# Scores from row tiles instead of stacked copies, a new order of the first feed-forward steps, and up1's low part and the last gate's root on GpSimd

## The chip, the cores and the metric

The kernel runs on all 8 cores of one Trainium2 chip. Each core works on its own, without collectives. The metric is device time in microseconds (us) of the slowest core; three runs of the kernel before gave a median of 198.36 us (198.0 to 198.76).

## The reference

One pre-norm transformer layer on `x` of 4 x 1024 x 512, float32:

```python
x = x + attn(layernorm(x))          # linear attention with decay, 16 heads of 32
x = x + ffn(layernorm(x))           # gated, 1408 wide

# attn, in blocks of m tokens:
q, k = silu(q), silu(k)
o    = (q * q_decay) @ kv + ((q @ k.T) * diag_decay) @ v
kv   = block_decay * kv + (k * k_decay).T @ v
o    = u * o * rsqrt(mean(o * o) + eps);  out = o @ W_out.T

# ffn: weights are -1, 0 or 1, with a scale for each output
h   = silu((x @ gate_w.T) * gate_s) * ((x @ up_w.T) * up_s)
out = (h @ down_w.T) * down_s
```

## The kernel before

**Tiling.** A core owns 512 tokens (half of one sequence): four tiles of 128. It also reads the 512 tokens ahead of them (zeros for a first half) and makes from them only the state with which its own attention starts (the prefix). Attention runs in blocks of 128 tokens, `c` = 0 to 3.

**Two parts.** Every float32 operand of a large matmul is split into a float16 high part and a float16 low part, after scaling by powers of two, and a product is three matmuls (`TERMS`: high by high, high by low, low by high). ScalarE writes the high part from the raw float32 (`high`, L754), VectorE the low part as raw times scale minus high (`low`, L1110 and for the down weights L1107). Before `high` can run, the squares of a weight are summed (`square`, L771 on ScalarE), added over partitions by TensorE (`norms`) and turned into scales by a chain of small VectorE operations (`powers`, `gate_up_scales`).

**Looks.** A low part that is all zero need not be multiplied. For each piece of a feed-forward weight (`gate0` to `gate2`, `up0` to `up2`, `down0` to `down2`) a *look* takes the largest magnitude of its low part, on VectorE (`look`, L1133) or on ScalarE (L797, for the pieces in `ACT_LOOKS`). TensorE adds these over partitions (`look(i)`, L579), VectorE turns the sum into a flag (`read_look(i)`, L1139), and TensorE loads the flag into a register and branches (`either_way`) between code with two terms (exact) and with three. With the reference's weights the exact code runs.

**Stages on TensorE.** Prefix projections and state; own keys and queries (`ko`, `qo`, features by tokens); values (`vo`) and gates (`u`) by tokens; the four attention blocks with `from_state`, `scores`, `from_chunk`, `new_state`; the output projection `wo`; 22 feed-forward steps; the down projection in three pieces. `STEPS` is an explicit order: 8 chunks of the hidden width for the first 256 tokens, the same 8 for the last 256, then the last 3 for each. In step `k` TensorE makes gate and up in one PSUM bank (`gate_up`, L564), ScalarE takes silu of the gate half (L990), VectorE multiplies (the stt at L1360, which frees the bank), ScalarE copies the high part (`hidden_high`, L754) and VectorE subtracts (`hidden_low`, L1352).

**Scores before.** `scores(c)` is one matmul a head, K = 96: high, low and high of the key's 32 features stacked over partitions against high, high and low of the query. The stacks are made by 24 DMAs within SBUF on the SP queue (`stack`, L334), 12 from `k_parts` and 12 from `q_parts`; the loads of `gate1` and `up1` stand behind them in that queue, and TensorE waits for both stacks before `scores(0)`.

**Order.** Each engine's instructions are one list, written by hand; what runs at which step stands in tables: `FFN_SQUARES`, `FFN_HIGHS`, `FFN_LOWS` (step to weight pieces, for ScalarE's squares, its high parts and VectorE's low parts), `LOOK_AT` (after which step TensorE does `look(i)`), `LOOK_READ_AT` (before which step's multiply VectorE reads it), `ACT_LOOKS_AT`, and `GT_AT`, `GT_SPLIT_AT`, `WO_AT`, `RES_AT`, `X2_AT`: the steps at which the last attention tile's transposes (`gt`), their split, the last output projection `wo(3)`, its residual with the normalisation of tiles 2 and 3, and those tiles' transposes (`x2`) are inserted. `look(1)` (over `gate1`, `up1`) stands inside `wo(3)`, behind 8 of its 12 matmuls; the branch it decides stands before step 4. `look(2)` (over `gate2`, `up2`) decides the branch before step 16. PSUM banks are claimed in a ring, so a claim waits for the reader of the bank's last use.

**GpSimd before.** It makes `k0`'s low part (a multiplication, L1432, and a subtraction, L1411), decayed keys and queries, half of the low parts of the scores (`p_low`, L1411), the state's decay (L1402), and the reciprocal root of attention's blocks 0 to 2 (`gates`, L1488 to L1494); block 3's root is on VectorE, interleaved with `gate_up_scales(2)`.

Of the kernel before, what the change touches and what calls it, by code (L numbers as in the profile page):

```python
# [144 lines left out]
def build_program(nc, x_own, x_pre, w_in, w_down_s, small_in, out):  # L145

    OUT_TILES = [(t, 0, D) for t in range(NT - 1)] + [(NT - 1, i * D // 2, (i + 1) * D // 2) for i in range(2)]
    with ExitStack() as ctx:
# [49 lines left out]
        kd, k_parts, gt = parts(tmp, 0, [NT, D]), parts(tmp, 0, [HG, TOK]), parts(tmp, 0, [DC, TOK])  # L198
        q_parts = parts(gate_region, PIECE, [HG, TOK])
        v_pre = parts(stacks, 0, [NT, D])  # L200
        k_stack, q_stack = parts(stacks, 0, [H, TOK])
# [114 lines left out]
        def _(sp):  # L316
# [12 lines left out]
            def stack(src, dst, order, done, low):  # L329

                sp.wait_ge(low, HG)
                for r, s in enumerate(order):
                    for j in range(HPG):
                        sp.dma_start(dst.rearrange("p (g j) t -> p g j t", j=HPG)[r * DH:(r + 1) * DH, :, j, :],  # L334
                                     src[s][j * DH:(j + 1) * DH, :, :]).then_inc(done, 16)
# [1218 lines left out]
```

## Time and profile before

| | |
|---|---|
| median of three runs | 198.36 us (198.0 to 198.76) |
| the profiled execution | 199.06 us |
| its span on the slowest core | 197.2 us (cores: 193.6 to 197.2) |
| granted TensorE clock, mean of a core | 0.973 to 0.993 |
| busy on the slowest core | TensorE 89%, VectorE 79%, ScalarE 68%, GpSimd 25% |
| instructions on it | 3725 |

The span runs from the first to the last instruction of a core; the rest of the execution's time, 1.86 us, lies around it. All stages are read on core 0, the slowest.

### The profile page before, as it was taken

The page shows a single profiled execution, that of the slowest core. Times are in us where ns is not written, and L with a number is a line of the kernel's source. Part 1 is how long each engine was busy: PE and PEld are TensorE (multiplying, and loading weights), DVE is VectorE, ACT ScalarE, POOL GpSimd, SP SyncE. Part 2 cuts the span into 40 slices and gives each one's busy share as a digit, 9 for nine tenths or more (in the row PEclk, how much of TensorE's full clock was granted, in tenths as well). Part 3 has the DMA queues.
Part 4 walks back from the last instruction along what each step waited for, and adds up shares of the span by engine and source line. Part 5 has one row for each costly group of instructions (what it writes and reads, how often), then busy time and mean ns, then how long its engine had stood idle before and what let it go on. Part 6 is the DMA issues. An engine that isn't in the chain of part 4 may idle for free.

```text
span 197.2 us, 3725 instructions; the slowest of 8 cores (193.6 to 197.2 us)
## 1 busy us (share of the span) xinstructions
PE 176.3 (89%) x1352; PEld 117.7 (60%) x1352; DVE 155.0 (79%) x360; ACT 133.7 (68%) x261; POOL 49.6 (25%) x65
## 2 busy tenths in 40 slices
PE   7959898999999997998889999969999799888970
PEld 7953444755444554775775557627989689353640
DVE  2589789978993988988988989998689686992090
ACT  4699798897999466699968668995584696500000
POOL 2024040899002515763588500000000000000000
PEclk9999999999999999999978999987999999999996
DMA  4999805004156777993011056205000000000032
GB/s 103 289 263 378 251 3 213 3 0 150 66 213 148 171 168 159 282 333 130 12 44 55 0 191 239 105 3 216 2 0 3 0 3 3 0 3 0 3 125 94
DMA packets 8582, 21.83 MB, mean 111 GB/s; under 512 B 1008, under 2 KB 4336, under 8 KB 7408
## 3 DMA queue, kind: packets, MB, share of 16 engines
q1 hardware_dynamic: 8416, 21.50, 35.0%
q8 instruction: 16, 0.26, 0.6%
q10 hardware_dynamic: 144, 0.02, 0.1%
q14 instruction: 6, 0.05, 0.1%
HBM read 17.32 MB, written 1.05 MB: 93 GB/s over the span
## 4 chain that ended last, share of the span: by engine, by line
DVE 32%; ACT 23%; PE 20%; DMA 8%; issue 8%; SPq 4%; POOL 2%; ACTq 0%; DVEq 0%; POOLq 0%
DVE kvq_up L1110 5%; DMA raw<-w_k 4%; DMA raw<-w_gate 4%; SPq L334 4%; PE main L434 4%; PE main L564 3%; DVE kd_region L1360 3%; DVE stacks L1107 3%; PE sc_ps L720 3%; ACT gate_region L771 3%; ACT kvq_up L771 2%; PE main L720 2%; ACT att_h L754 2%; ACT stacks L754 2%; PE sc_ps L564 2%
## 5 line engine op out<-in xcount | busy, mean ns | idle before, releaser
L471 PE MATMUL main<-xto_region,kvq_up 128*128 128x512 f16 x84 | 18.4, 379 | 0.0
L564 PE MATMUL main<-pre_v,gate_region 128*128 128x256 f16 x88 | 14.1, 285 | 1.8 <-issue 1.8
L754 ACT ACTIVATE att_h<-kd_region 128x256 f16<-128x256 f32 x22 | 9.0, 410 | 7.4 <-DVE kd_region L1360 7.0
L471 PEld LDWEIGHTS main<-xto_region,kvq_up 128*128 128x128 f16 x84 | 8.2, 100 | 9.4
L564 PE MATMUL main<-pre_v,kvq_up 128*128 128x256 f16 x88 | 13.9, 282 | 0.0
L1411 POOL TENSOR_TENSOR tmp<-kd_region,tmp 128x512 f16<-128x512 f32 x7 | 9.5, 1357 | 15.4 <-DVE xb L1063 8.1
L1110 DVE SCALAR_TENSOR_TENSOR kvq_up<-raw,w_scale,kvq_up 128x2048 f16<-128x2048 f32 (+2 forms) x7 | 12.0, 1728 | 1.7 <-ACT kvq_up L754 1.7
L564 PE MATMUL sc_ps<-pre_v,kvq_up 128*128 128x256 f16 x88 | 13.2, 273 | 0.0
L564 PE MATMUL sc_ps<-pre_v,gate_region 128*128 128x256 f16 x88 | 13.2, 272 | 0.0
L771 ACT ACTIVATE kvq_up<-raw 128x512 bf16<-128x512 f32 (+2 forms) x14 | 11.2, 798 | 1.6 <-DMA raw<-w_k 1.6
L720 PE MATMUL main<-stacks,att_h 128*128 128x512 f16 x44 | 10.0, 379 | 1.8 <-DVE att_h L1352 0.9
L598 PE MATMUL sc_ps<-ones 128*128 128x128 f32 x70 | 10.5, 321 | 1.1 <-DVE ones L1218 1.1
L564 PEld LDWEIGHTS main<-pre_v,gate_region 128*128 128x128 f16 x88 | 8.6, 103 | 4.4 <-issue 2.1
L434 PE MATMUL main<-kvq_up,xto_region 128*128 128x512 f16 x48 | 11.0, 379 | 0.0
L598 PEld LDWEIGHTS sc_ps<-ones 128*128 128x128 f32 x70 | 10.2, 236 | 1.1 <-DVE ones L1218 1.1
L754 ACT ACTIVATE kvq_up<-raw,w_scale 128x1024 f16<-128x1024 f32 (+2 forms) x8 | 10.5, 1352 | 0.1
L720 PE MATMUL sc_ps<-stacks,att_h 128*128 128x256 f16 (+1 forms) x66 | 10.3, 308 | 0.0
L564 PEld LDWEIGHTS main<-pre_v,kvq_up 128*128 128x128 f16 x88 | 9.0, 102 | 1.4
L434 PE MATMUL main<-wo_region,tmp 128*128 128x512 f16 x36 | 9.5, 408 | 0.0
L1352 DVE TENSOR_TENSOR att_h<-kd_region,att_h 128x256 f16<-128x256 f32 x22 | 9.1, 415 | 0.2 <-ACT att_h L754 0.2
L564 PEld LDWEIGHTS sc_ps<-pre_v,kvq_up 128*128 128x128 f16 x88 | 8.6, 98 | 1.0
L564 PEld LDWEIGHTS sc_ps<-pre_v,gate_region 128*128 128x128 f16 x88 | 8.6, 99 | 1.0
(228 smaller groups left out, 448.6 us busy)
## 6 DMA issues: line engine op xcount, KB each, us to landing
raw<-w_gate SPq DMA_DIRECT2D x2, 1024.0 KB, 6.6
raw<-w_up SPq DMA_DIRECT2D x2, 1024.0 KB, 8.3
stacks<-tmp SPq DMA_DIRECT2D x12, 128.0 KB, 2.3
stacks<-gate_region SPq DMA_DIRECT2D x12, 128.0 KB, 2.3
xa<-x_pre SPq DMA_DIRECT2D x2, 512.0 KB, 7.5
raw<-w_v SPq DMA_DIRECT2D x2, 512.0 KB, 10.7
xb<-x_own SPq DMA_DIRECT2D x1, 1024.0 KB, 14.0
raw<-w_q SPq DMA_DIRECT2D x1, 1024.0 KB, 16.1
```

The lines of the kernel that those rows point to most:

```text
L334: sp.dma_start(dst.rearrange("p (g j) t -> p g j t", j=HPG)[r * DH:(r + 1) * DH, :, j, :], src[s][j * DH:(j + 1) * DH, :, :]).then_inc(don ...
L434: last = nc.tensor.matmul(ps[:], a[s][:, c, tile(t)], weight(m, w, c), start=(n == 0 and c == 0 and w == 0), stop=(n == len(passes) - 1 an ...
L471: last = nc.tensor.matmul(ps[:], weight(m, s, c)[:, g * P:(g + 1) * P], a[w][:, c, :], start=(c == 0 and n == 0), stop=(c == DC - 1 and n ...
L564: last = nc.tensor.matmul(ps[:, i * HALF:(i + 1) * HALF], weight(m, w, c)[:, cc * P:(cc + 1) * P], x2t[part][:, cc, tok], start=(part == 0 ...
L598: nc.tensor.matmul(score[HPG - 1][:, 0:P], ones[:], ones[:], start=True, stop=True)
L720: last = nc.tensor.matmul(ps[:, a:b], h_t[s][:, c, tile(t)], weight("down", w, c)[:, a:b], start=(c == 0 and n == 0), stop=(c == FC - 1 an ...
L754: copy = lambda dst, src, **k: nc.scalar.activation(dst, src, ACT.Copy, **k)
L771: last = nc.scalar.activation(flat[p][1][:, cols].bitcast(BF16), raw_of(n)[:, cols], ACT.Square, accum_out=ss[:, g, col:col + 1], scale=un ...
L1107: last = stt(flat[p][1][:, cols], raw_of(n)[:, cols], sc_dn[:, b0 + b:b0 + b + 1], flat[p][0][:, cols], ALU.mult, ALU.subtract)
L1110: last = stt(flat[p][1], raw_of(n), w_scale[:, g, scale_no(p):scale_no(p) + 1], flat[p][0], ALU.mult, ALU.subtract)
L1352: tt(h_t[1][:, c, tok], h32[:, k % 2, :], h_t[0][:, c, tok], ALU.subtract).then_inc(h_lo, 1)
L1411: sub = lambda out_, a, b: nc.gpsimd.tensor_tensor(out_, a, b, ALU.subtract)
```

## The change

- **Scores.** The stacks and their 24 DMAs are gone. `scores(c)` multiplies `k_parts` by `q_parts` directly, K = 32, three terms a head in turn: 48 matmuls instead of 16, four neighbours on four row groups and four PSUM banks. `k_parts` and `q_parts` move into the region that held the stacks. The loads of `gate1` and `up1` no longer stand behind the stacks. `scores(0)` is issued ahead of `u(0)`.
- **Around scores(0).** VectorE weighs block 0's scores ahead of the third own decayed key (`kd_own_made(2)`), and ScalarE makes their high parts ahead of `u_out(0)` and `kd_high(NT + 2)`.
- **GpSimd.** At its end it multiplies raw `up1` by its scale in place (2048 columns), subtracts the high part in two halves of 1024 and does block 3's root between them. VectorE does neither any more.
- **First steps.** `gt` and its split come one step earlier, VectorE's part of the split and `gate1`'s low part ahead of step 0; `up1`'s look is after step 1 instead of 3, `look(1)` is read before step 2's multiply instead of step 3's. Squares, high and low parts of `down0`, `down2`, `gate2` and `up2` come later; `gate_up_scales(2)` is interleaved with the normalisation at step 3.
- **look(2)** moves from step 13 to 14 on TensorE, and its reading from before step 14's multiply to before step 15's.
- **End.** ScalarE does the looks of `down1` and `down2`; the last branch has its two sides swapped.

```diff
-GT_AT, WO_AT, RES_AT, X2_AT = 2, 3, 3, 6
-GT_SPLIT_AT = 1
+GT_AT, WO_AT, RES_AT, X2_AT = 1, 3, 3, 6
+GT_SPLIT_AT = 0
...
-FFN_SQUARES = {0: ("down0",), 3: ("down2",), 8: ("down1",)}
-FFN_HIGHS = {2: ("gate2",), 3: ("up2",), 13: ("down0",), 15: ("down1",), 17: ("down2",)}
+FFN_SQUARES = {3: ("down0",), 7: ("down2",), 8: ("down1",)}
+FFN_HIGHS = {6: ("gate2",), 9: ("up2",), 13: ("down0",), 15: ("down1",), 17: ("down2",)}
...
-LOOK_AT, LOOK_READ_AT = {13: 2, 20: 3}, {3: 1, 14: 2, 19: 3}
-FFN_LOWS = {1: ("up1",), 7: ("gate2",), 9: ("up2",), 15: ("down0",)}
-ACT_LOOKS = ("gate0", "up0", "gate1", "up1")
-ACT_LOOKS_AT = {0: "gate1", 3: "up1"}
+LOOK_AT, LOOK_READ_AT = {14: 2, 20: 3}, {2: 1, 15: 2, 19: 3}
+FFN_LOWS = {8: ("gate2",), 11: ("up2",), 15: ("down0",)}
+ACT_LOOKS = ("gate0", "up0", "gate1", "up1", "down1", "down2")
+ACT_LOOKS_AT = {0: "gate1", 1: "up1"}
+POOL_LOWS = ("k0", "up1")
...
-            sp.wait_ge(pe["stp"], 1)
-            stack(k_parts, k_stack, (0, 1, 0), k_stacked, k_lo)
-            stack(q_parts, q_stack, (0, 0, 1), q_stacked, q_lo)
             load("gate1")
             load("up1")
...
-                for h in range(H):
-                    g, j = divmod(h, HPG)
-                    last = nc.tensor.matmul(score[j][:, g * C:(g + 1) * C], k_stack[0:3 * DH, h, tile(c)],
-                                            q_stack[0:3 * DH, h, tile(c)], start=True, stop=True, skip_group_check=True)
+                for g in range(HG):
+                    for s, w in TERMS:
+                        for j in range(HPG):
+                            rows = slice(j * DH, (j + 1) * DH)
+                            last = nc.tensor.matmul(score[j][:, g * C:(g + 1) * C], k_parts[s][rows, g, tile(c)], q_parts[w][rows, g, tile(c)],
+                                                    start=(g == 0 and (s, w) == TERMS[0]), stop=(s, w) == TERMS[-1], skip_group_check=True,
+                                                    tile_position=(j * DH, 0))
...
-                with te.If(some == 0):
-                    exact()
+                first, second = (exact, general) if i < len(LOOKS) - 1 else (general, exact)
+                with te.If(some == 0 if first is exact else some != 0):
+                    first()
...
             token_major("vo", xto, 2, "v")
+            scores(0)
             weights_ready(te, "u")
             token_major("u", xto, 0, "u")
             k_transposes(2)
-            scores(0)
...
             v_high("vo", v_own, 2, NT + 2)
+            p_high(0, 0)
+            p_high(0, 1)
             u_out(0)
             kd_high(NT + 2)
-            p_high(0, 0)
-            p_high(0, 1)
             v_high("vo", v_own, 3, NT + 3)
...
             v_low("vo", v_own, 2, NT + 2)
-            kd_own_made(2)
             weigh(0, 0)
             weigh(0, 1)
+            kd_own_made(2)
...
+            residual(2)
+            gated(3)
             low("gate1")
-            in_turn(gates(3), gate_up_scales(2))
-            gated(3)
-            residual(2)
-
+            x_low("gt", gt, 3, g_hi, 3, 1.0, bank_of["gt", 3])
...
-                    in_turn(layer_norm(x2, xn2, 2, 2, xn2_ready, True))
+                    in_turn(layer_norm(x2, xn2, 2, 2, xn2_ready, True), gate_up_scales(2))
...
             low("down1")
-            look("down1")
             low("down2")
             read_look(4)
-            look("down2")
             read_look(5)
...
+            n = PIECE_NO["up1"]
+            scaled, hi, lo = raw_of(n), *flat["up1"]
+            pool.wait_ge(w_hi, n + 1)
+            link(nc.gpsimd.tensor_scalar(scaled, scaled, w_scale[:, GROUP_OF["up1"], 1:2], 1.0, ALU.mult, ALU.mult))
+            sub(lo[:, 0:2 * D], scaled[:, 0:2 * D], hi[:, 0:2 * D])
+            gates(NT - 1)
+            sub(lo[:, 2 * D:4 * D], scaled[:, 2 * D:4 * D], hi[:, 2 * D:4 * D]).then_inc(pool_low["up1"], 1)
```

## Rows read from the trace of the kernel before

**Rows 1.** The page's first part: busy us, share of the span, instructions.
```profile
PE 176.3 (89%) x1352; PEld 117.7 (60%) x1352; DVE 155.0 (79%) x360; ACT 133.7 (68%) x261; POOL 49.6 (25%) x65
```

**Rows 2.** Timeline of TensorE: start, length, line, operation [idle before <- releaser].
```profile
78.31 1.05 PE L508 MATMUL sc_ps<-stacks 96*128 96x128 f16 x16 [1.35 <-issue]
...
82.47 1.11 PE L519 MATMUL main<-state,xb 128*128 128x128 f32 x8
...
86.90 1.36 PE L536 MATMUL main<-pre_v,att_h 128*128 128x32 f16 x48
...
118.76 0.60 PE L564 MATMUL main<-pre_v,gate_region 128*128 128x256 f16 x4 [0.20 <-issue]
...
127.20 1.89 PE L434 MATMUL main<-wo_region,tmp 128*128 128x512 f16 x8
...
130.67 0.60 PE L579 MATMUL main<-low_max,ones 128*128 128x1 f32 x4 [1.58 <-ACT junk L797]
...
157.66 0.60 PE L564 MATMUL main<-pre_v,gate_region 128*128 128x256 f16 x4 [1.23 <-issue]
...
175.61 0.38 PE L579 MATMUL sc_ps<-low_max,ones 128*128 128x1 f32 x2 [0.91 <-DVE low_max L1133]
...
178.59 3.61 PE L720 MATMUL main<-stacks,att_h 128*128 128x512 f16 x16 [0.83 <-issue]
```

**Rows 3.** Windows: stretch, busy of PE, PEld, DVE, ACT, POOL; PEclk, DMA, GB/s.
```profile
132.00:136.00 4.00, 3.64 (x20) 2.54 (x20) 3.55 (x16) 2.77 (x6) 0.00 (x0) 0.57 0.58 213
141.10:149.40 8.30, 8.30 (x79) 7.46 (x78) 6.84 (x10) 6.16 (x18) 0.00 (x0) 1.00 0.01 2
```

**Rows 4.** Timeline of GpSimd.
```profile
13.42 1.12 POOL L1432 TENSOR_SCALAR att_h<-raw,w_scale 128x1024 f32<-128x1024 f32 x1 [11.79 <-DVE w_scale L1090]
14.66 2.13 POOL L1411 TENSOR_TENSOR kvq_up<-att_h,kvq_up 128x1024 f16<-128x1024 f32 x1
...
83.63 2.55 POOL L1411 TENSOR_TENSOR att_h<-gate_region,att_h 128x1024 f16<-128x1024 f32 x1 [0.53 <-ACT att_h L754]
...
91.65 0.27 POOL L1488 TENSOR_SCALAR rms<-ss_o,sc_out 128x1 f32<-128x1 f32 x1 [4.48 <-ACT main L845]
...
95.02 0.26 POOL L1494 TENSOR_SCALAR rms<-rms,sc_out 128x1 f32<-128x1 f32 x1
...
109.25 2.13 POOL L1411 TENSOR_TENSOR att_h<-gate_region,att_h 128x1024 f16<-128x1024 f32 x1
```

**Rows 5.** Timeline of VectorE.
```profile
15.53 1.28 DVE L1058 TENSOR_SCALAR ln_y<-mv 128x2 f32<-128x2 f32 x1
...
79.52 0.68 DVE L1151 TENSOR_TENSOR kd_region<-main,k_decay 128x512 f32<-128x512 f32 x1
...
113.64 0.17 DVE L1058 TENSOR_SCALAR ln_y<-mv 128x2 f32<-128x2 f32 x1
...
132.20 0.75 DVE L1206 SCALAR_TENSOR_TENSOR xa<-main,sc_out,xa 128x512 f32<-128x512 f32 x1
...
139.88 0.48 DVE L1360 SCALAR_TENSOR_TENSOR kd_region<-sc_ps,sc_up,kd_region 128x256 f32<-128x256 f32 x1 [0.93 <-ACT kd_region L990]
...
156.48 0.15 DVE L1139 TENSOR_SCALAR lossy<-main 128x1 int32<-128x1 f32 x1
158.60 0.48 DVE L1360 SCALAR_TENSOR_TENSOR kd_region<-main,sc_up,kd_region 128x256 f32<-128x256 f32 x1 [1.98 <-ACT kd_region L990]
```

**Rows 6.** Timeline of ScalarE.
```profile
77.79 0.59 ACT L754 ACTIVATE u_sb<-main 128x512 f32<-128x512 f32 x1
...
82.49 1.06 ACT L754 ACTIVATE att_h<-gate_region 128x1024 f16<-128x1024 f32 x1
...
127.66 1.56 ACT L754 ACTIVATE gate_region<-raw,w_scale 128x1536 f16<-128x1536 f32 x1
...
130.97 0.71 ACT L771 ACTIVATE stacks<-raw,unit 128x512 bf16<-128x512 f32 x1
...
155.67 2.54 ACT L754 ACTIVATE stacks<-wu_region,sc_dn 128x512 f16<-128x512 f32 x4
```

More of the change, by code:

```diff
@@ L180, in build_program @@
         tmp = sb("tmp", [DC * TOK])
-        stacks = sb("stacks", [H * TOK])
+        stacks = sb("stacks", [3 * PIECE])
         att_h = sb("att_h", [FC * TOK])
@@ L197, in build_program @@
         v_own, x2t = parts(pre_v, 0, [NT, D]), parts(pre_v, 0, [DC, TOK])
[L198 to L201, printed above, removed]
+        kd, gt = parts(tmp, 0, [NT, D]), parts(tmp, 0, [DC, TOK])
+        v_pre, q_parts, k_parts = parts(stacks, 0, [NT, D]), parts(stacks, PIECE, [HG, TOK]), parts(stacks, 2 * PIECE, [HG, TOK])
         k_t, q_t = xa, xb
@@ L265, in build_program @@
         squares = sem("squares")
-        w_hi, w_lo, k0_low = sem("w_hi"), sem("w_lo"), sem("k0_low")
+        w_hi, w_lo, pool_low = sem("w_hi"), sem("w_lo"), {p: sem(f"{p}_low") for p in POOL_LOWS}
         looked, act_looked = sem("looked"), sem("act_looked")
@@ L308, in low_done @@
         def low_done(piece):
-            return (k0_low, 1) if piece == "k0" else (w_lo, PIECE_NO[piece])
+            if piece in POOL_LOWS:
+                return pool_low[piece], 1
+            return w_lo, PIECE_NO[piece] + 1 - sum(PIECE_NO[p] < PIECE_NO[piece] for p in POOL_LOWS)
         block = ctx.enter_context(nc.Block())
@@ L327, in rows @@
                 return x[t0 * C:(t0 + n) * C, :].rearrange("(t p) f -> p t f", p=P)
[L329 to L335, printed above, removed]
             sp.dma_start(xa[:, 0:2, :], rows(x_pre, 0, 2)).then_inc(xp_loaded[0], 16)
@@ L496, in scores @@
                 if c == 0:
-                    te.wait_ge(k_stacked, STACK_DMAS)
-                    te.wait_ge(q_stacked, STACK_DMAS)
+                    te.wait_ge(k_lo, HG)
+                    te.wait_ge(q_lo, HG)
                     te.wait_ge(state_ready, 1)
@@ L592, in either_way @@
                 with te.Else():
-                    general()
+                    second()
             def keep_warm(n):
@@ L796, in look @@
                     act.wait_ge(act_looked, ACT_LOOKS.index(p))
-                nc.scalar.activation(junk[:], flat[p][1].bitcast(I32), ACT.Abs, accum_out=low_max[:, i, n:n + 1]).then_inc(act_looked, 1)
+                nc.scalar.activation(junk[:, 0:PIECES[PIECE_NO[p]][3] * D // 2], flat[p][1].bitcast(I32), ACT.Abs,
+                                     accum_out=low_max[:, i, n:n + 1]).then_inc(act_looked, 1)
             def x_high(kind, dst, t, done, scale, ps):
@@ L926, in _ @@
             high("up0")
-            act.wait_ge(k_stacked, STACK_DMAS)
             kd_high(NT)
@@ L991, in _ @@
                                      scale=sc_gate[:, c:c + 1]).then_inc(silu_done, 1)
+                if k == GT_SPLIT_AT:
+                    x_high("gt", gt, 3, g_hi, 1.0, bank_of["gt", 3])
                 if k in ACT_LOOKS_AT:
                     look(ACT_LOOKS_AT[k])
-                if k == GT_SPLIT_AT:
-                    x_high("gt", gt, 3, g_hi, 1.0, bank_of["gt", 3])
                 if k >= 1:
@@ L1005, in _ @@
             hidden_high(2 * FC - 1)
+            look("down1")
+            look("down2")
         @block.vector
@@ L1187, in kv_add @@
                 last.then_inc(freed["st"], 1)
-            def gates(c):
-                dve.wait_ge(freed["o"], c + 1)
-                vv, t, y, r = (rms[:, k, c:c + 1] for k in range(4))
-                yield from linked(ts(vv, ss_o[:, c:c + 1], SIGMA2, RMS_EPS, ALU.mult, ALU.add))
-                yield from rsqrt(y, t, vv)
-                ts(r, y, SIGMA_R, None, ALU.mult).then_inc(r_ready, 1)
             def gated(c):
```

9 lines of the change are left out of this document (2 added, 7 removed).

## The prediction

> **What bounds the kernel now.** I read the page's busy shares first, then the chain of waits for TensorE, then TensorE's timeline at each of its stops, the clock by windows, and last the other three engines around those stops. The shares say that TensorE is the fullest engine, 89%, with VectorE at 79% [rows 1]: no single engine is the bound everywhere, so a change is worth what it does to the wait that ends last in each stage. The reader should see five stops of TensorE [rows 2]: 1.35 us ahead of `scores(0)`, for the stacks of the SP queue; 1.58 ahead of `look(1)`, for ScalarE's look at `up1`; 1.23 ahead of step 16, for the reading of `look(2)`; 0.91 and 0.83 in the down projection, for looks on VectorE. Behind the second, the granted clock has a mean of 0.57 over 4 us [rows 3]: part of it at the 1.2 GHz level, which loses 4 x 0.43 = 1.7 us. The change is aimed at four of these stops. The question is which engine sets the time once they are gone.
>
> **1. Scores without stacks: +0.9.** The 24 DMA issues and their waits go, and with them the 1.35 us stop; the loads of `gate1` and `up1` leave SP's queue earlier, and I count nothing for that, since ScalarE's list stands ahead of their use. What replaces the stop is a new order on ScalarE. `u_out(0)` ran at 77.79, long before anyone needed it [rows 6]; now it stands behind both `p_high(0)`, which wait for VectorE's weighing. VectorE is busy until its third decayed key at 79.52, and the weighing gains only that operation's place, 0.7 us [rows 5]. So the second `p_high(0)`, which ended at 82.49 + 1.06 = 83.55 [rows 6], now ends at about 82.9, and `u_out(0)` 0.6 later, 83.5. `from_state(0)` claims the bank that this copy frees; it ran at 82.47 [rows 2] and can't now before that: +1.0. The decayed key's copy stands behind `u_out(0)`, GpSimd's subtraction behind that, and in GpSimd's queue behind it the state's decay and `p_low(0)`, which started at 83.63 [rows 4]; `from_chunk(0)` waits for it.
> The 48 matmuls are not in the trace. The nearest row is another 48 short ones, `from_chunk`'s, 1.36 us against 1.05 for today's 16 [rows 2]: +0.3 a block. Of 1.3 us I keep +0.9, since the later blocks end in a wait for ScalarE rather than for the scores. Bounds: +0.6 if the 48 take no longer than the 16; +3.0 if each costs what one of the 16 does, 48 x 1.05 / 16 = 3.15 us.
> The Trainium skill, "TensorE: Matmul & The Clock Gate", Part 3 (packing small matmuls), has four row tiles run at once, at a measured 3.07 times; by it the 48 would take about 0.9 us and the whole sum be some 0.4 lower, an estimate that no row here shows.
>
> **2. up1's low part and the last root on GpSimd: +2.1.** VectorE is rid of a 2048-wide low part and of the root. But GpSimd starts on this when its last `p_low` ends, 109.25 + 2.13 = 111.4 [rows 4], and its multiplication (twice `k0`'s 1.12, for twice the columns) and first subtraction (2.13, `k0`'s columns) then lie on 111.4 to 115.8. That is where VectorE normalises tiles 0 and 1, a chain of small operations from 113.64 on [rows 5], for which TensorE waits at once. Rows show what such company costs: the same operation of the chain takes 0.17 us alone and took 1.28 at 15.53, where it ended with GpSimd's subtraction of 14.66 to 16.79 [rows 4, 5]. One of the chain's eleven operations meets the subtraction's start and waits for its end: +2.1. Bounds: 0, if the chain slips ahead; +2.6, if the multiplication (1.12 for half the columns [rows 4]) holds it too.
> The Trainium skill, "SBUF — State Buffer", the section on its two separate sides, says that any GpSimd operation holds the port pair it shares with VectorE for the whole instruction, which would make the multiplication hold the chain as well and the sum about 0.5 higher. No row shows a one-input operation doing it.
> The root itself, 95.02 + 0.26 - 91.65 = 3.6 us in GpSimd's form [rows 4], ends well before `gated(3)` has its turn; the second subtraction ends before ScalarE asks for it. Both cost nothing while low(`gate1`) and the residuals keep VectorE busy; without that cover the root would cost 1 to 2.
>
> **3. Steps 0 to 4: -0.8.** Call F the start of step 0, 118.76 [rows 2]; after 1 and 2 it is 3.0 later. From F to `wo(3)` TensorE took 127.20 - 118.76 = 8.4. Now `up1`'s look is ready in time, so `look(1)` follows eight of the twelve matmuls (1.9) at F + 10.3 and is read at F + 10.5, ahead of step 2's multiply; VectorE then does two multiplies (0.48) and two subtractions (taken as long) before `residual(3)`: F + 12.4, against 132.20 - 118.76 = 13.4 [rows 5], -1.0. I add 0.2 for the scales interleaved with the normalisation. TensorE gains more here, 1.6 us of stop and 1.7 of clock, but from here on it runs ahead of VectorE, and the next point, the flag of `look(2)`, comes from VectorE.
>
> **4. Steps 6 to 12: +2.2.** ScalarE's high parts of `gate2` and `up2` (1.56 each) and the squares of `down2` (3 x 0.7) come now at steps 6, 9 and 7: 1.6 + 1.6 + 2.1 = 5.2 us [rows 6]. In that stretch, 141.1 to 149.4, ScalarE was idle for 8.3 - 6.2 = 2.1 us [rows 3]. VectorE's multiplies of steps 8 to 10 therefore wait 3.1 us more for silu. The 0.93 that VectorE waited for step 6 [rows 5] goes, since TensorE is ahead: net +2.2. Bounds: 0 and +3.1.
>
> **5. The reading of look(2): +3.1.** It stood at 156.48, ahead of step 14's multiply; TensorE's step 16 started 1.2 us later [rows 2, 5]. Now it stands ahead of step 15's, so behind step 14's multiply and a subtraction. That multiply started at 158.60 because ScalarE made `down0`'s high part (2.54 from 155.67 [rows 6]) ahead of silu(14), and this order is unchanged. Multiply and subtraction, 0.48 each, end at 159.6: 3.1 later. TensorE had done step 15 at 157.66 - 1.23 = 156.4, so nothing covers it. Lower bound 1.0, the two operations alone, if `down0`'s high part no longer stands in the way.
>
> **6. Down projection: -0.7.** ScalarE's looks take `down1`'s off VectorE, whose low part of `down2` starts sooner; and VectorE is less far behind TensorE here. Both stops, 0.91 and 0.83, go: -1.7. But TensorE will have waited over 4 us (1.23 and terms 4 and 5, less what it loses itself) ahead of step 16, and the stop of 1.58 was followed by 1.7 us of lost clock; part of the slow stretch passes during the wait, so I put +1.0. Bounds -1.7 and 0. The swapped last branch is hidden behind matmuls already queued.
>
> **Sum.** 0.9 + 2.1 - 0.8 + 2.2 + 3.1 - 0.7 = +6.8 us: a span of 204.0 for 197.2. The profiled execution took 199.06, 0.7 above the median, with 1.86 around its span; the same step from the median is 198.36 + 6.8 = 205.2 us.
>
> **Rivals.**
> - **TensorE, not VectorE, sets step 16** (the other side). If VectorE reads the flag no later than TensorE's own work needs it, terms 4 and 5 vanish, the 1.23 us stop with them, and TensorE's gains at `look(1)` pass through: 0.9 + 2.1 - 1.6 - 1.7 - 1.2 - 1.7 = -3.2, 195.2 us. For it: VectorE sheds a 2048-wide low part, a root and two looks. Against: its reading at 156.48 came after step 15's end, with less in front of it than now. It decides once VectorE is less than one step, some 2 us (8.4 / 4), behind TensorE at step 14. 0.17. Half-way, 197.4 to 199.3: 0.11.
> - **GpSimd and VectorE pass each other.** Term 2 is 0: 198.36 + 4.7 = 203.1; with the multiplies' waits of term 4 filled by it, down to 201. For it: the chain's operations are short and could run ahead of GpSimd's first. Against: 15.53 [rows 5]. 0.20.
> - **Row tiles run one after another.** Term 1 is +3.0: 207.3. For it: nothing shows them overlapping. Against: `from_chunk`'s 48. 0.09.
> - My sum as it stands, 203 to 207: 0.40. Beyond 208: 0.03.
>
> **Range and chances.** Runs of this kernel lie within 0.4 us of their median, so about 0.5%, 1 us, is what a measurement tells from no change. From the cases: faster 0.17, within 0.5% 0.11, slower 0.72. The range 197.4 to 208.0 leaves out the first rival and the far end; the likeliest case's own is 203 to 207.
>
> **What would show it.** Term 1: `from_state(0)` starts ahead of or behind 83. Term 2: an operation of the first normalisation above 1.5 us. Term 3: no stop ahead of `look(1)`, full clock in steps 4 to 6. Terms 4 and 5: VectorE's waits for silu in steps 8 to 10, and a stop of 4 us or more ahead of step 16. Term 6: no stops for looks after it, and 1.2 GHz in step 16. The prediction is wrong if step 16 starts before 160, or if the scores take over 2 us a block.

## The result: 4% slower, and the profile after

| | before | after |
|---|---|---|
| median of five runs | 198.53 us (198.0 to 204.62) | 206.48 us (204.78 to 207.25) |
| profiled execution | 199.06 us | 204.78 us |
| its span on the slowest core | 197.2 us (core 0) | 203.0 us (core 3) |

The ratio is 1.0394 (95%: 1.035 to 1.0437). The profiled execution of after is its fastest, so the profiles differ by 5.7 us and the medians by 8. To compare kernels more finely than by their slowest core I use two things. The *median core* of a kernel is the median span over the cores of all its executions: 202.65 us for the changed kernel, 194.65 to 195.15 for the kernel before in four sets, so a difference of 0.5 is no more than chance. Executions in which the clock of one die fell behind, or that took over 1.5% longer than the fastest of their kernel, are left out of the ratios and of the times given with them, while the median core keeps every execution and leaves out single cores with a mean granted clock under 0.94. And the landmarks below are medians over the eight cores of one profiled execution: the start of `from_state(0)`, of the norms of `gu1` behind the attention blocks, of the first `x2` transposes (which wait for the normalisation), of step 0, of `look(1)`, of `look(3)` behind step 20, and the end of the span.

```
kernel                from_state(0) norms  x2     step 0  look(1) look(3)  end
before                      81.85   98.52 115.57  117.93  129.94  165.38 195.30
after                       82.78  100.35 119.27  121.94  131.64  174.88 202.40
e1_flag_early               82.66   99.31 118.22  120.73  131.19  170.19 198.35
e2_scalar_early             82.78   99.51 118.41  120.81  131.66  172.80 200.70
e3_root_first               82.98  100.78 117.87  120.29  130.97  174.53 202.70
e4_first_block              79.98   97.93 116.84  119.44  128.89  172.12 199.80
f1_up1_on_vector            82.78   99.72 116.78  119.13  129.66  172.61 200.30
f2_flag_and_block           80.36   98.30 117.22  119.64  128.93  168.15 196.25
f3_three_back               80.32   98.27 115.34  117.69  128.16  165.85 194.45
t1_tiles_only               80.28   98.23 115.30  117.65  129.57  163.97 194.05
t2_read_later               81.62   98.45 115.51  117.86  129.78  169.51 198.50
b1_highs_and_flag           81.56   98.20 115.25  117.61  129.37  163.66 194.55
b2_best                     80.06   98.00 115.06  117.45  129.17  163.74 193.45
f4_flag_two_earlier         80.23   98.18 115.24  117.67  128.12  163.60 193.20
```

From before to after: +1.8 to the norms, +1.9 from there to the transposes, +0.3 to step 0, +5.5 from step 0 to `look(3)`, -2.4 behind it: +7.1.

The page's first part, core 3:

```profile
PE 177.8 (88%) x1480; PEld 117.6 (58%) x1480; DVE 150.8 (74%) x345; ACT 135.5 (67%) x265; POOL 59.0 (29%) x78
```

VectorE has 4.2 us less to do than in [rows 1], and the kernel is slower: busy time is not what moved. TensorE's timeline:

```profile
82.84 1.67 PE L515 MATMUL main<-state,xb 128*128 128x128 f32 x8 [2.38 <-ACT u_sb L751]
84.44 1.47 PE L503 MATMUL sc_ps<-stacks 32*128 32x128 f16 x48
...
91.78 0.85 PE L503 MATMUL sc_ps<-stacks 32*128 32x128 f16 x48
...
119.62 1.11 PE L405 MATMUL main<-cst,xb 128*128 128x128 f32 x8 [1.89 <-DVE xb L1059]
...
122.34 1.06 PE L560 MATMUL main<-pre_v,gate_region 128*128 128x256 f16 x4
...
132.58 0.50 PE L575 MATMUL main<-low_max,ones 128*128 128x1 f32 x4
...
157.23 0.61 PE L575 MATMUL main<-low_max,ones 128*128 128x1 f32 x4 [1.00 <-DVE low_max L1129]
...
164.92 1.01 PE L560 MATMUL main<-pre_v,gate_region 128*128 128x256 f16 x4 [5.32 <-DVE kd_region L1349]
...
183.33 0.38 PE L575 MATMUL sc_ps<-low_max,ones 128*128 128x1 f32 x2 [0.64 <-ACT junk L794]
...
185.31 3.62 PE L717 MATMUL main<-stacks,att_h 128*128 128x512 f16 x16
```

Against [rows 2]: the stops ahead of `scores(0)`, of `look(1)` and of the second down piece are gone, as the change meant; the one for the look behind the first down piece is shorter, 0.64 us for 0.91, and waits for ScalarE now. In their place stand 2.38 us ahead of `from_state(0)`, 1.89 ahead of the transposes, and 5.32 for 1.23 ahead of step 16. Windows, columns as in [rows 3]:

```profile
134.00:138.00 4.00, 3.20 (x28) 2.66 (x29) 3.83 (x22) 3.62 (x11) 0.00 (x0) 1.00 0.50 164
165.00:169.00 4.00, 4.00 (x21) 2.90 (x21) 3.61 (x6) 1.87 (x5) 0.00 (x0) 0.54 0.00 0
```

The slow clock behind `look(1)` is gone (1.00 for 0.57), and it is back behind step 16's stop: a mean of 0.54 over the window, for the most part the 1.2 GHz level. GpSimd, VectorE and ScalarE:

```profile
112.73 2.41 POOL L1493 TENSOR_SCALAR raw<-raw,w_scale 128x2048 f32<-128x2048 f32 x1
115.22 2.14 POOL L1396 TENSOR_TENSOR kvq_up<-raw,kvq_up 128x1024 f16<-128x1024 f32 x1
...
121.56 2.13 POOL L1396 TENSOR_TENSOR kvq_up<-raw,kvq_up 128x1024 f16<-128x1024 f32 x1
```

```profile
115.41 1.97 DVE L1039 TENSOR_TENSOR ln_y<-ln_y 128x2 f32<-128x2 f32 x1
...
117.81 0.16 DVE L1039 TENSOR_TENSOR ln_y<-ln_y 128x2 f32<-128x2 f32 x1
...
121.63 0.68 DVE L1139 SCALAR_TENSOR_TENSOR pre_v<-main,pre_v 128x512 f16<-128x512 f32 x1
122.59 0.75 DVE L1196 SCALAR_TENSOR_TENSOR xa<-main,sc_out,xa 128x512 f32<-128x512 f32 x1 [0.28 <-PE main L427]
...
130.94 0.42 DVE L1341 TENSOR_TENSOR att_h<-kd_region,att_h 128x256 f16<-128x256 f32 x1 [0.85 <-ACT att_h L751]
133.12 0.16 DVE L1135 TENSOR_SCALAR lossy<-main 128x1 int32<-128x1 f32 x1 [1.76 <-PE main L575]
...
147.44 0.48 DVE L1349 SCALAR_TENSOR_TENSOR kd_region<-main,sc_up,kd_region 128x256 f32<-128x256 f32 x1 [1.95 <-ACT kd_region L984]
...
159.24 0.48 DVE L1349 SCALAR_TENSOR_TENSOR kd_region<-sc_ps,sc_up,kd_region 128x256 f32<-128x256 f32 x1
...
163.01 0.48 DVE L1349 SCALAR_TENSOR_TENSOR kd_region<-main,sc_up,kd_region 128x256 f32<-128x256 f32 x1 [2.04 <-ACT kd_region L984]
...
163.75 0.15 DVE L1135 TENSOR_SCALAR lossy<-main 128x1 int32<-128x1 f32 x1
```

```profile
82.21 0.58 ACT L751 ACTIVATE u_sb<-main 128x512 f32<-128x512 f32 x1
...
160.08 2.54 ACT L751 ACTIVATE stacks<-wu_region,sc_dn 128x512 f16<-128x512 f32 x4
```

One operation of the normalisation took 1.97 us, the same one 0.16 three places on: it ended with GpSimd's subtraction (115.22 + 2.14 = 117.36). From the multiply of step 12 (159.24) to the reading of `look(2)` (163.75) are 4.5 us; the multiply of step 14, between them, waited for silu, which stood behind `down0`'s high part (160.08).

### The profile page after: what moved, and what is told of

Read it like the earlier page. It is cut to its first block, busy times and chain, and to the rows that moved or that the text cites. A ratio compares the mean times of both kernels' runs of the same rounds, so it can differ in the third digit from the quotient of the medians.

```text
span 203.0 us, 3958 instructions; the slowest of 8 cores (201.4 to 203.0 us)
## 1 busy us (share of the span) xinstructions
PE 177.8 (88%) x1480; PEld 117.6 (58%) x1480; DVE 150.8 (74%) x345; ACT 135.5 (67%) x265; POOL 59.0 (29%) x78
## 3 DMA queue, kind: packets, MB, share of 16 engines
HBM read 17.32 MB, written 1.05 MB: 91 GB/s over the span
## 4 chain that ended last, share of the span: by engine, by line
DVE 30%; PE 25%; ACT 22%; issue 9%; POOL 7%; DMA 4%; SPq 1%; DVEq 0%; ACTq 0%; POOLq 0%
PE sc_ps L560 5%; DVE kvq_up L1106 5%; PE main L560 5%; PE main L427 5%; DMA raw<-w_k 4%; ACT att_h L751 3%; PE sc_ps L717 3%; ACT kvq_up L751 3%; PE main L717 2%; DVE kd_region L1349 2%; ACT stacks L751 2%; ACT stacks L768 2%; POOL rms L1477 2%; DVE ln_y L1039 2%; ACT kvq_up L768 2%
## 5 line engine op out<-in xcount | busy, mean ns | idle before, releaser
L560 PE MATMUL main<-pre_v,gate_region 128*128 128x256 f16 x88 | 14.7, 294 | 5.7 <-DVE kd_region L1349 5.3
L560 PE MATMUL main<-pre_v,kvq_up 128*128 128x256 f16 x88 | 14.6, 293 | 0.0
L595 PE MATMUL sc_ps<-ones 128*128 128x128 f32 x70 | 10.0, 312 | 1.1 <-DVE ones L1208 1.1
L1106 DVE SCALAR_TENSOR_TENSOR kvq_up<-raw,w_scale,kvq_up 128x512 f16<-128x512 f32 (+2 forms) x6 | 9.7, 1624 | 1.7 <-ACT kvq_up L751 1.7
L1349 DVE SCALAR_TENSOR_TENSOR kd_region<-main,sc_up,kd_region 128x256 f32<-128x256 f32 x11 | 5.3, 482 | 7.1 <-ACT kd_region L984 6.9
L751 ACT ACTIVATE kvq_up<-raw,w_scale 128x1024 f16<-128x1024 f32 (+2 forms) x8 | 10.5, 1352 | 0.1
L595 PEld LDWEIGHTS sc_ps<-ones 128*128 128x128 f32 x70 | 9.7, 227 | 1.1 <-DVE ones L1208 1.1
```

The costliest lines, as they stand in the source:

```text
L560: last = nc.tensor.matmul(ps[:, i * HALF:(i + 1) * HALF], weight(m, w, c)[:, cc * P:(cc + 1) * P], x2t[part][:, cc, tok], start=(part == 0 ...
L595: nc.tensor.matmul(score[HPG - 1][:, 0:P], ones[:], ones[:], start=True, stop=True)
L751: copy = lambda dst, src, **k: nc.scalar.activation(dst, src, ACT.Copy, **k)
L1106: last = stt(flat[p][1], raw_of(n), w_scale[:, g, scale_no(p):scale_no(p) + 1], flat[p][0], ALU.mult, ALU.subtract)
L1349: stt(h32[:, k % 2, :], bank_of["gu", k][:, HALF:2 * HALF], sc_up[:, c:c + 1], silu_g[:, k % 2, :], ALU.mult, ALU.mult).then_inc(freed["gu ...
```

## The experiments

### The four suspects, one by one

**e1_flag_early.**

```diff
-LOOK_AT, LOOK_READ_AT = {14: 2, 20: 3}, {2: 1, 15: 2, 19: 3}
+LOOK_AT, LOOK_READ_AT = {13: 2, 20: 3}, {2: 1, 14: 2, 19: 3}
```

> The changed kernel with one table put back: look(2) after step 13 and its flag read ahead of step 14's multiply, so not behind the multiply that waits for down0's high part. Theory (the order of VectorE's list sets the start of step 16): the flag is read about 3 us earlier, the gap from step 12's multiply to the reading falls from 4.5 us to 1.7 as in the kernel before, step 16 starts about 3 us earlier against step 0, and the time is 203 to 203.5 us for the changed kernel's 206.5. Rival (VectorE and ScalarE are that late in any order, and TensorE meets the wait at a later step or in the down projection): the stop of 5.3 us is only shared out, the time is within 1 us of 206.5.

Measured: 201.8 and 203.4 us in two executions, ratio to before 1.028 (1.0025 to 1.0534); the median core 199.4, 3.3 under the changed kernel. From step 0 to `look(3)` 49.5 us for 52.9. VectorE, around the reading:

```profile
158.74 0.48 DVE L1349 SCALAR_TENSOR_TENSOR kd_region<-sc_ps,sc_up,kd_region 128x256 f32<-128x256 f32 x1
...
160.39 0.15 DVE L1135 TENSOR_SCALAR lossy<-main 128x1 int32<-128x1 f32 x1
162.51 0.48 DVE L1349 SCALAR_TENSOR_TENSOR kd_region<-main,sc_up,kd_region 128x256 f32<-128x256 f32 x1 [1.98 <-ACT kd_region L984]
```

The same multiply waits the same 2 us, but the flag no longer stands behind it: 1.65 us from step 12's multiply, as in the kernel before. The theory holds. What is left is a stop of 2.75 us ahead of `look(2)` itself, for VectorE's look at `up2`:

```profile
156.73 1.01 PE L575 MATMUL main<-low_max,ones 128*128 128x1 f32 x4 [2.75 <-DVE low_max L1129]
```

**e2_scalar_early.**

```diff
-FFN_SQUARES = {3: ("down0",), 7: ("down2",), 8: ("down1",)}
-FFN_HIGHS = {6: ("gate2",), 9: ("up2",), ...
-FFN_LOWS = {8: ("gate2",), 11: ("up2",), 15: ("down0",)}
+FFN_SQUARES = {0: ("down0",), 3: ("down2",), 8: ("down1",)}
+FFN_HIGHS = {2: ("gate2",), 3: ("up2",), ...
+FFN_LOWS = {7: ("gate2",), 9: ("up2",), 15: ("down0",)}
...
             low("gate1")
+            in_turn(gate_up_scales(2))
...
-                    in_turn(layer_norm(x2, xn2, 2, 2, xn2_ready, True), gate_up_scales(2))
+                    in_turn(layer_norm(x2, xn2, 2, 2, xn2_ready, True))
```

> The changed kernel with ScalarE's squares of down0 and down2 and the high parts of gate2 and up2 put back at the early steps 0, 3, 2 and 3, VectorE's low parts at 7 and 9, and the scales they need ahead of step 0's multiply. Theory (5.2 us of ScalarE's work moved into steps 6 to 9 make VectorE wait for silu): VectorE's waits for silu in steps 8 to 10, 4.0 us together, fall to under 1 us, step 16 starts 2 to 3 us earlier against step 0, and the time is about 204 us. Rival (the early place only moves the work ahead of look(1), so TensorE loses there what it gains later): the look at up1 comes 3 us or more later, a stop of over 1 us ahead of look(1) is back, and the time is 206 to 207.

Measured: 203.4 to 206.2 us, ratio 1.0352 (1.0189 to 1.0516); the median core 200.8, 1.9 lower. The silu waits, 4.0 us in steps 7, 8 and 10 (0.84, 1.95, 1.17; I had written steps 8 to 10), fell to one of 0.77, as the theory has it, but from step 0 to `look(3)` only 0.9 came back: the scales, thirteen small operations alone on VectorE, now took 2.3 us ahead of step 0's multiply, and the stop ahead of step 16 is still 4.1 us. Between the two.

**e3_root_first.**

```diff
+            gates(NT - 1)
             n = PIECE_NO["up1"]
...
-            gates(NT - 1)
```

> The changed kernel with GpSimd's root of the last block ahead of up1's multiplication and subtractions instead of between them, so GpSimd has no wide operation while VectorE normalises tiles 0 and 1. Theory (one small operation of the normalisation waits for GpSimd's subtraction to end, 1.97 us instead of 0.16): no operation of that chain is over 0.5 us, step 0 starts about 1.8 us earlier, and the time is about 204.7 us. Rival (the chain is late for other reasons, or the stall moves to VectorE's next operations, so the reading of look(2) comes when it came): step 0 starts within 0.5 us of 122.3 in the span, or step 16 keeps its place; the time is 206 to 207.

Measured: 205.3 to 206.8 us, ratio 1.0414 (1.0217 to 1.0611); the median core 202.65, unchanged. From the norms to the transposes it has 17.1 us, for 18.9 in the changed kernel and 17.1 before: the stall is gone from there, and step 0 starts 1.65 us earlier. VectorE and GpSimd a little later, on core 7:

```profile
122.54 1.60 DVE L1191 SCALAR_TENSOR_TENSOR o_sb<-u_sb,rms,o_sb 128x512 f32<-128x512 f32 x1
124.07 4.22 DVE L1106 SCALAR_TENSOR_TENSOR gate_region<-raw,w_scale,gate_region 128x2048 f16<-128x2048 f32 x1
```

```profile
121.63 1.97 POOL L1494 TENSOR_SCALAR raw<-raw,w_scale 128x2048 f32<-128x2048 f32 x1
123.69 6.58 POOL L1396 TENSOR_TENSOR kvq_up<-raw,kvq_up 128x1024 f16<-128x1024 f32 x2
```

`gated(3)` takes 1.60 us for 0.75, `gate1`'s low part 4.22 for 2.35, GpSimd's two subtractions 6.58 for twice 2.13. The stall has moved to the next operation of VectorE that meets GpSimd. The rival holds.

**e4_first_block.**

```diff
+            u_out(0)
+            kd_high(NT + 2)
             p_high(0, 0)
             p_high(0, 1)
-            u_out(0)
-            kd_high(NT + 2)
...
+            kd_own_made(2)
             weigh(0, 0)
             weigh(0, 1)
-            kd_own_made(2)
```

> The changed kernel with ScalarE's and VectorE's lists around block 0 as before: u_out(0) and the decayed key's copy ahead of the high parts of block 0's scores, the third decayed key ahead of the weighing; scores still from row tiles. Theory (from_state(0) waits for the bank that u_out(0) frees): the stop of 2.4 us ahead of from_state(0) goes, that block and all behind it come about 1 us earlier, and the time is 205.5 us. Rival (block 0 waits for its scores' high parts whatever stands ahead of them): the stop moves to from_chunk(0), the norms behind the blocks start within 0.4 us of 100.7, and the time is 206 to 207.

Measured: 202.6 to 205.5 us, ratio 1.0303 (1.0173 to 1.0434); the median core 200.05, 2.6 lower. TensorE on core 0:

```profile
79.89 1.11 PE L515 MATMUL main<-state,xb 128*128 128x128 f32 x8
...
81.46 0.85 PE L503 MATMUL sc_ps<-stacks 32*128 32x128 f16 x48 [0.46 <-DVE gate_region L1167]
...
90.12 2.76 PE L427 MATMUL main<-wu_region,xto_region 128*128 128x512 f16 x12 [1.52 <-ACT main L843]
```

`from_state(0)` has no stop and starts 2.8 us earlier (landmarks), the norms 2.4. The place is the theory's, the size more than twice it. The clock accounts for most of the difference. The stop of 2.38 us stands on all eight cores of the changed kernel, but only on five the granted clock is 0.50 or 0.51 behind it, from 84 to 86 us (core 3's rows above: 1.67 for 1.11, 1.47 for 0.85), and there the norms start 17.7 to 17.9 us behind `from_state(0)`. On the other three the clock stays at 1.00 and they start 16.5 behind it. In e4 the clock is 1.00 on all eight and the norms start 17.9 to 18.0 behind `from_state(0)`, because `u(2)` waits for ScalarE (1.52 us above). So the order by itself is worth some 2.8 - 1.5 = 1.3 us, near the theory's 1, and the clock another 1.4 on five cores of eight.

### Parts of the change alone, in the kernel before

**t1_tiles_only.** `scores` and `stacks` of the change, all orders as before.

```diff
-            stack(k_parts, k_stack, (0, 1, 0), k_stacked, k_lo)
-            stack(q_parts, q_stack, (0, 0, 1), q_stacked, q_lo)
...
-                    last = nc.tensor.matmul(score[j][...], k_stack[0:3 * DH, h, tile(c)], ...
+                for g in range(HG):
+                    for s, w in TERMS:
+                        for j in range(HPG):
+                            last = nc.tensor.matmul(score[j][...], k_parts[s][rows, g, tile(c)], ...
```

> The kernel before with the scores alone changed: 48 matmuls on row tiles, no stacks and none of their 24 DMAs, all orders and tables as before. The changed kernel's trace has 0.85 us for 48 of them, so the blocks themselves lose nothing. Theory (the stop of 1.35 us ahead of scores(0) goes, but ScalarE's list sets the pace of the blocks behind it): from_state(0) about 1.5 us earlier, the norms behind the blocks only 0.5 earlier, the time 0.3 to 1 us under that of the kernel before. Rival (row tiles load the engine or the ports more than the single row shows): the blocks take longer and the time is 0.5 us or more above the kernel before.

Measured: 198.3 us in ten runs, ratio 0.997 (0.9938 to 1.0003). `from_state(0)` starts 1.6 us earlier, the norms 0.3: `u(2)` waits 1.53 us for ScalarE where it waited 0.83. The theory, at the small end; a gain that this measurement can't tell from none (the median core is 195.15, as for the kernel before in the same set).

**t2_read_later.**

```diff
-LOOK_AT, LOOK_READ_AT = {13: 2, 20: 3}, {3: 1, 14: 2, 19: 3}
+LOOK_AT, LOOK_READ_AT = {14: 2, 20: 3}, {3: 1, 15: 2, 19: 3}
```

> The kernel before with look(2) one step later alone: after step 14 instead of 13 on TensorE, its flag read ahead of step 15's multiply instead of step 14's. Theory (the flag then stands behind the multiply that waits for down0's high part): the reading comes 3 us later, the stop of 1.2 us ahead of step 16 grows to over 4, the clock falls to its lower level behind it, and the time is 3 to 4 us above the kernel before, about 202. Rival (the order only hurts in the changed kernel, where ScalarE is late already): 1 us or less.

Measured: 203.1 to 204.0 us, ratio 1.023 (1.0177 to 1.0282); the median core 199.05, 3.9 over the kernel before. TensorE at step 16, and VectorE ahead of it:

```profile
158.97 0.60 PE L564 MATMUL main<-pre_v,gate_region 128*128 128x256 f16 x4 [4.12 <-DVE kd_region L1360]
```

```profile
157.03 0.48 DVE L1360 SCALAR_TENSOR_TENSOR kd_region<-main,sc_up,kd_region 128x256 f32<-128x256 f32 x1 [2.04 <-ACT kd_region L990]
...
157.76 0.15 DVE L1139 TENSOR_SCALAR lossy<-main 128x1 int32<-128x1 f32 x1
```

One step's place of a look and its reading, an instruction of 0.15 us, costs 2.3% (the interval is 1.8 to 2.8), and like amounts in either kernel (3.9 here, 3.3 in e1). The theory.

### Putting it back together

**f1_up1_on_vector.**

```diff
-FFN_LOWS = {8: ("gate2",), ...
+FFN_LOWS = {1: ("up1",), 8: ("gate2",), ...
-ACT_LOOKS_AT = {0: "gate1", 1: "up1"}
+ACT_LOOKS_AT = {0: "gate1", 3: "up1"}
-POOL_LOWS = ("k0", "up1")
+POOL_LOWS = ("k0",)
```

and the reading of `look(1)` ahead of step 3's multiply; of GpSimd's end only the root stays.

> The changed kernel with up1's low part back on VectorE behind step 1's multiply, its look and the reading of look(1) back at step 3; the last root stays on GpSimd. Theory (GpSimd's subtraction makes VectorE wait about as long as VectorE's own low part would take, 1.9 to 2.4 us, wherever it stands, so the move is worth nothing): no operation of the normalisation is over 0.5 us, step 0 starts about 1.9 us earlier, VectorE gives it back behind step 1, and the time is within 1 us of the changed kernel's 206.5. Rival 1 (the move is worth the 2.35 us that it takes off VectorE): 208.5 or more. Rival 2 (the stall in the normalisation is pure loss): 204.5 or less.

Measured: 203.6 to 204.6 us, ratio 1.0263 (1.0193 to 1.0333); the median core 200.3, 2.35 lower. My theory fell: the second rival holds. The normalisation is 1.9 us shorter, and VectorE's 2.34 us come back as only 0.5 from step 0 to `look(3)`, because they fill time in which VectorE waited (another 0.6 of the landmarks' difference lies ahead of the norms, where nothing differs):

```profile
127.47 2.34 DVE L1106 SCALAR_TENSOR_TENSOR kvq_up<-raw,w_scale,kvq_up 128x2048 f16<-128x2048 f32 x1
...
130.25 0.49 DVE L1349 SCALAR_TENSOR_TENSOR kd_region<-sc_ps,sc_up,kd_region 128x256 f32<-128x256 f32 x1
...
131.70 0.16 DVE L1135 TENSOR_SCALAR lossy<-main 128x1 int32<-128x1 f32 x1 [0.62 <-PE main L575]
```

In the changed kernel VectorE waited 0.85 and 1.76 us there (130.94 and 133.12 above), and step 2's multiply, behind the reading, came at 133.20.

**f2_flag_and_block** (e1 and e4 together).

> The changed kernel with the two edits together that helped most one by one: look(2) after step 13 and read ahead of step 14's multiply, and the lists around block 0 as before. One by one they took 3.4 and 2.4 us off the median core's span. Theory (they act on different stages and add): 5.5 to 6 us off, a time of 200.5 to 201. Rival (both shorten the same wait): no more than 3.5 us off, 203 or more.

Measured: 199.1 and 201.3 us in two executions, ratio 1.015 (1.0077 to 1.0222); the median core 196.65, 6.0 lower: they add.

**f3_three_back** (e1, e4 and f1 together).

> The changed kernel with three edits put back together: look(2) and its reading one step earlier, the lists around block 0, and up1's low part on VectorE behind step 1 (its look and the reading of look(1) at step 3). One by one they took 3.4, 2.4 and 2.3 us off the median core's span of 202.6. Theory (three separate terms that add): 8 us off, the median core at 194.5 for 195.1 in the kernel before, a time of 197.5 to 198.5, so nearly the whole of the change's cost is in these three. Rival (up1's low part on VectorE costs 2 us once the flag of look(2) is read early, since VectorE's list is then what step 16 waits for): the median core at 196.5 or more, a time of 200 or more.

Measured: 198.4 us, ratio 1.0009 (0.9963 to 1.0055); the median core 194.6 for 194.7. The three edits carry as much as the whole loss. What f3 keeps of the change, with gains and costs of its own, sums to nothing: VectorE's waits for silu are still there, 0.84, 1.96 and 0.81 us on core 5.

**b1_highs_and_flag**, in the kernel before:

```diff
-FFN_HIGHS = {2: ("gate2",), 3: ("up2",), ...
+FFN_HIGHS = {4: ("gate2",), 5: ("up2",), ...
-LOOK_AT, LOOK_READ_AT = {13: 2, 20: 3}, {3: 1, 14: 2, 19: 3}
+LOOK_AT, LOOK_READ_AT = {12: 2, 20: 3}, {3: 1, 13: 2, 19: 3}
```

> The kernel before with two tables changed: ScalarE's high parts of gate2 and up2 at steps 4 and 5 instead of 2 and 3, so behind the look at up1, and look(2) after step 12, read ahead of step 13's multiply. Theory (ScalarE's 1.56 us of high part ahead of up1's look makes the stop of 1.58 us ahead of look(1), and the place of the reading makes that of 1.2 ahead of step 16): look(1) comes 1.5 us earlier with the clock at its upper level behind it, the stop ahead of step 16 falls under 0.5, and the time is 2 to 3 us under the kernel before, about 196. Rival (as in the changed kernel, ScalarE's later high parts make VectorE wait for silu of steps 5 and 6, and the flag is read no earlier against step 0): within 1 us of the kernel before.

Measured: 198.4 us, ratio 1.0017 (0.9984 to 1.0049). A miss: the theory had 196. ScalarE's look at `up1`, and TensorE, on core 0:

```profile
127.67 1.06 ACT L797 ACTIVATE junk<-kvq_up 128x1024 bf16<-128x1024 int32 x1 [1.20 <-DVE kvq_up L1110]
```

```profile
128.87 0.61 PE L579 MATMUL main<-low_max,ones 128*128 128x1 f32 x4 [1.43 <-ACT junk L797]
...
166.98 3.61 PE L720 MATMUL main<-stacks,att_h 128*128 128x512 f16 x16 [1.80 <-DVE att_h L1352]
```

With ScalarE's high part out of the way, the look waits for VectorE's low part, which had been hidden behind it. And the stop ahead of step 16 is gone, but 1.80 us stand ahead of the first down piece, where 0.93 did.

**b2_best** (b1, t1's scores, and the looks of `down1` and `down2` on ScalarE).

> The kernel before with those two tables, and two parts of the change besides: the scores from row tiles without stacks, and the looks of down1 and down2 on ScalarE. Theory (the parts of the change that take something off the path, without those that put something on it): 0.2 us for the scores and 0.8 to 1.7 for the two stops in the down projection beyond the kernel with the tables alone, a time of 194.5 to 195.5. Rival (the stops in the down projection only move to its last subtractions): no gain beyond the tables' own.

Measured: 197.3 us, ratio 0.9956 (0.9921 to 0.999). The tables gave nothing, and so the time misses the theory's 194.5 to 195.5; the two parts gave 1.1 us together (0.9 on the median core), as expected of them.

**f4_flag_two_earlier** (f3 and these tables).

```diff
-FFN_HIGHS = {6: ("gate2",), 9: ("up2",), ...
+FFN_HIGHS = {4: ("gate2",), 5: ("up2",), ...
-LOOK_AT, LOOK_READ_AT = {13: 2, 20: 3}, {3: 1, 14: 2, 19: 3}
+LOOK_AT, LOOK_READ_AT = {12: 2, 20: 3}, {3: 1, 13: 2, 19: 3}
-FFN_LOWS = {1: ("up1",), 8: ("gate2",), 11: ("up2",), ...
+FFN_LOWS = {1: ("up1",), 7: ("gate2",), 9: ("up2",), ...
```

> The changed kernel with the three edits put back, and besides: ScalarE's high parts of gate2 and up2 at steps 4 and 5 instead of 6 and 9, VectorE's low parts of them at 7 and 9 instead of 8 and 11, look(2) after step 12 and read ahead of step 13's multiply. What it keeps of the change: row tiles, gt and its split one step earlier, gate1's low part ahead of step 0, the scales interleaved with the normalisation, the looks of down1 and down2 on ScalarE. Theory (TensorE still waits 2.75 us ahead of look(2) for VectorE's look at up2, and that wait is the last term left): it goes, the median core falls from 194.6 to about 192.5, a time of 196 to 196.5, under both kernels. Rival (VectorE's and ScalarE's lists of steps 4 to 21 are as long as TensorE's, so the wait moves to the first down matmuls, as it did for the kernel before with its tables changed): the median core at 193.5 or more, a time of 197.3 or more.

Measured: 196.55 us, ratio 0.9923 (0.9894 to 0.9952), the median core 193.45: under both kernels. TensorE on core 1:

```profile
149.41 0.61 PE L575 MATMUL sc_ps<-low_max,ones 128*128 128x1 f32 x4 [0.72 <-DVE low_max L1129]
...
167.84 3.61 PE L717 MATMUL main<-stacks,att_h 128*128 128x512 f16 x16 [1.80 <-DVE att_h L1341]
```

Of the 2.75 us, 0.72 are left, and 1.80 stand ahead of the first down piece, where six of f3's eight cores had no stop: the time is near the theory's, but the median core, theory 192.5, is at the rival's 193.5, and the wait did what the rival said. What the change is good for is in this kernel: the earlier `gt` and `look(1)` (10.5 us behind step 0 for 12.0), the tiles, the looks on ScalarE. Which of them gives how much is not shown: b2, the kernel before with the last two and these tables, has 0.9956 (0.9921 to 0.999), and the intervals overlap.

## Why the prediction was right, and where a size was off

The forecast, +6.8 us and 205.2, met 206.48, inside the likeliest case's own range; its signs came out but two: the waits for silu stood in steps 7, 8 and 10, forecast for 8 to 10, and one stop for a look, 0.64 us, is left in the down projection. That the sum is so near, +6.8 for +7.1 by the landmarks, is in part luck: term 1 came out 0.9 over, terms 3 to 5 came out 0.8 under. By the landmarks, and from step 0 on by the slowest cores:

- **Term 1, +0.9: measured +1.8 to the norms.** This is the term that was mis-sized, by two errors of opposite sign. The scores were priced at 1.36 us a block, from `from_chunk`'s 48; they took 0.85, less than the 16 before. The prediction's estimate by the Trainium skill, "TensorE: Matmul & The Clock Gate", Part 3, was about 0.9, and the trace agrees. So the block's own part was -0.3 (t1). The new order around block 0 was priced by the wait that it makes, +1.0, and cost 2.4 (e4): `from_state(0)` itself started at 82.78 for 81.85, as forecast, but without `u_out(0)` in the way it could have used what the tiles had saved, 79.98. And the sum has nothing for the clock behind this new stop, though term 6 has it for the one ahead of step 16: on five cores of eight it made the stretch to the norms 1.4 us longer.
- **Term 2, +2.1: measured +2.2 to step 0** (1.9 and 0.3), by the mechanism named. GpSimd's multiplication cost the chain nothing here: it ended at 115.14, and the chain's first operation with two SBUF inputs came at 115.41. That it can hold VectorE e3 shows: `gated(3)` took 1.60 to 1.63 us for 0.75 on all eight cores, and on core 7 it ended 0.54 us behind the multiplication that it ran beside. What I had not seen is that the stall isn't tied to the normalisation (e3), and that VectorE had room for `up1` (f1).
- **Terms 3 to 5, +4.5 from step 0 to step 16: measured 42.6 us for 38.9 [rows 2], +3.7.** `residual(3)` came at F + 12.5, forecast F + 12.4. The waits for silu in steps 7 to 10 were 4.0 us. The reading stood 4.5 us behind step 12's multiply for 1.65, +2.9, forecast +3.1. e1 and t2 show that place alone to be worth 3 to 4 us, clock and all. Term 4's +2.2 no run shows by itself: e2 brought 0.9 back behind step 0, with the scales moved too, and f3 keeps the waits for silu and is level with the kernel before.
- **Term 6, -0.7:** behind `look(3)` 27.5 us for 29.9, -2.4; the five steps ahead of it took 10.5 us for 8.7, part of them at the lower clock, +1.8: together -0.6. Both parts were larger than I put them (-1.7 and +1.0), and the stops were other ones: 0.83 and the 0.93 ahead of the first down piece went, 0.91 became 0.64.
- **The rivals.** TensorE did not set step 16; GpSimd and VectorE did not pass each other; the tiles did overlap. f4 shows the first rival's condition met: with the flag two steps earlier the stop ahead of step 16 is gone, and the kernel is faster. In b1 it is gone too, and the time is that of the kernel before, for the wait stands ahead of the down projection.

Not settled: why the same stop of 2.38 us lowered the clock on five cores and not on three, and what ScalarE's part (e2) is worth. It gave 1.9 on the median core, where its landmarks show 0.9 behind step 0; the rest lies ahead of the norms, where that kernel is the same as the changed one, and where in its profiled execution three cores, not five, took the longer stretch behind `from_state(0)`. So part of it is chance.

## What to carry to other kernels

Price a move in an in-order list by what stands in front of the instruction in its new place: a flag of 0.15 us, one multiply later, cost 2.3%, because that multiply waited for silu behind a high part. Before work is taken off an engine, look whether it waits in that stretch; 2.35 us of VectorE's work filled idle time, and on GpSimd they stalled VectorE by 1.9. When a stop is removed, look what had been hidden behind it (b1): there the next releaser ended nearly as late, 1.43 us of stop for 1.58.

## What the runs showed of the hardware

- **Two engines that hold each other up.** While GpSimd's subtractions ran, VectorE's operations with two SBUF inputs were held: 1.97 us for 0.16, 4.22 for 2.35, and GpSimd's own pair took 6.58 for 4.26. Those with one input in PSUM were not: 0.68 and 0.75 us at 121.63 and 122.59, inside GpSimd's 121.56 to 123.69. The Trainium skill, "SBUF — State Buffer", section "SBUF: two separate sides", says just this: an exclusive lock on a shared port pair, which VectorE needs for two SBUF inputs. The trace agrees. Two SBUF inputs are not the only case: the operation of 15.53 [rows 5] has one and was held too, 1.28 us for 0.17, on all eight cores (1.27 to 1.37).
- **It holds for a GpSimd operation with one input as well.** The multiplication by a scale held `gated(3)` in e3 (1.60 us for 0.75), and was held itself: 2.41 us in the changed kernel, where `gated(2)` ended 0.56 us behind its start, 1.97 in e3.
- **48 matmuls of K = 32 on row tiles take 0.85 us**, 18 ns each, where 16 of K = 96 took 1.05.
- **A wait can be paid twice.** Behind e1's stop of 2.75 us the granted clock of core 3 is 0.50 from 159 to 163 us, the 1.2 GHz level (0.59 to 1.00 on the others), and behind the changed kernel's 5.32 it is 0.54 from 165 to 169: its five steps to `look(3)` took 10.5 us for 8.7. Not every stop costs this: behind the same 2.38 us ahead of `from_state(0)` the clock fell on five cores of eight.
